# Head attention with weighted sums in column groups of TensorE and scores first in the iteration; tokens loaded once at the start

## The edit

In token attention the tokens are loaded by six transfers, issued first of all, into the residual, which the transposes now read too; the table and the weights follow on the same queue. The scale of the scores moves into the copy of the turned tokens, VectorE loses three operations per tile, and ScalarE gets one of them as a copy. In head attention v stands in the array (32 columns per head: 16 values, a one, zeros), the probabilities pass through, and four heads use four column groups; the sums come out turned, so that a copy on ScalarE and four transposes are added. The mask is added by 16 products that use 32 rows each in place of four. The order within an iteration changes on all engines: scores come first, and ScalarE's copies of other tiles stand ahead of the exponentials. Cut to its core:

```diff
+VCOLS = 32
...
-    k.causal = sb("causal", [P, P], BF16)
+    k.future = sb("future", [P, P], BF16)
+    k.futures = sb("futures", [P, 4, P], BF16)
...
+            dve.tensor_scalar(k.futures[:].rearrange("p c q -> p (c q)"), apart[:].rearrange("p c q -> p (c q)"),
+                              in_group_f[:, 0:1], MASKED, ALU.is_lt, ALU.mult)
...
-        xin, xT = sb("xin", [P, 2, D], F32), sb("xT", [P, 2, KD, P], F32)
-        mx, shift = sb("mx", [P, 2], F32), sb("shift", [P, 2], F32)
+        xT = sb("xT", [P, 2, KD, P], F32)
+        shift = sb("shift", [P, 2], F32)
         probs, total, recip = sb("probs", [P, 2, P], F32), sb("total", [P, 2], F32), sb("recip", [P, 2], F32)
         pT = sb("pT", [P, 2, P], F32)
-        scale = D ** -0.5
+
+        side_scale = D ** -0.25
+        LOADS = (0, 1, 2, 4, 8, 12, 16)
         block = k.block
-        DEPTH, FIRST = 4, 6
+        DEPTH, FIRST = 4, TILES
 
         @block.sync
         def _(sp):
-            def body(at):
-                if t := at(0):
-                    t.before(sp, S("ta_xT_turned"), 2)
-                    sp.dma_start(xin[:, t.par], k.io["x"][t.t, ::2, :]).then_inc(S(f"ta_xin{t.par}"), 16)
-                    sp.dma_start(k.h[:, t.t, :], k.io["x"][t.t, ::2, :]).then_inc(S(f"ta_xin{t.par}"), 16)
-            steps(sp, body, TILES, DEPTH, FIRST)
+            for j in range(len(LOADS) - 1):
+                of = slice(LOADS[j], LOADS[j + 1])
+                sp.dma_start(k.h[:, of, :], k.io["x"][of, ::2, :].rearrange("t p d -> p t d")).then_inc(S(f"ta_x{j}"), 16)
+            sp.wait_ge(S("init_made"), 1 + QV)
+            sp.dma_start(k.table1.rearrange("(p c) w -> p (c w)", p=P),
+                         k.init1[:].rearrange("p c w -> p (c w)")).then_inc(S("tables_set"), 16)
+            sp.dma_start(k.wqkv[:], k.io["wqkv"]).then_inc(S("weights_loaded"), 16)
...
+            sp.dma_start(k.shared_bf[:], k.io["shared"]).then_inc(S("weights_loaded"), 16)
...
-                    pe.wait_ge(S(f"ta_xin{t.par}"), t.lap() * 32 + 32)
+                    if t.const in LOADS:
+                        pe.wait_ge(S(f"ta_x{LOADS.index(t.const)}"), 16)
                     t.before(pe, S("ta_xT"), 2)
                     for c in range(KD):
-                        mm = pe.transpose(bank[t.par][:, c * P:(c + 1) * P], xin[:, t.par, c * P:(c + 1) * P], k.ident[:])
+                        mm = pe.transpose(bank[t.par][:, c * P:(c + 1) * P], k.h[:, t.t, c * P:(c + 1) * P], k.ident[:])
                     mm.then_inc(S("ta_xT_turned"), 1)
...
-                    act.copy(xT[:, t.par].rearrange("p c q -> p (c q)"), bank[t.par][:, 0:D]).then_inc(S("ta_xT"), 1)
+                    act.activation(xT[:, t.par].rearrange("p c q -> p (c q)"), bank[t.par][:, 0:D], ACT.Copy, scale=side_scale
+                                   ).then_inc(S("ta_xT"), 1)
+                if t := at(2):
+                    t.made(act, S("ta_pT_turned"))
+                    t.before(act, S("ta_out"), 2)
+                    act.copy(pT[:, t.par], bank[4 + t.par][:, 0:P]).then_inc(S("ta_pT"), 1)
                 if t := at(1):
                     t.made(act, S("ta_shift"))
                     t.before(act, S("ta_pT_turned"), 2)
+                    t.before(act, S("ta_recip"), 2)
                     act.activation(probs[:, t.par], bank[2 + t.par][:, 0:P], ACT.Exp, bias=shift[:, t.par:t.par + 1],
-                                   scale=scale, accum_out=total[:, t.par:t.par + 1]).then_inc(S("ta_probs"), 1)
+                                   accum_out=total[:, t.par:t.par + 1]).then_inc(S("ta_probs"), 1)
...
-                    t.before(dve, S("ta_shift"), 2)
-                    dve.tensor_reduce(mx[:, t.par:t.par + 1], bank[2 + t.par][:, 0:P], AX.X, ALU.max).then_inc(S("ta_max"), 1)
+                    t.before(dve, S("ta_probs"), 2)
+                    dve.tensor_reduce(shift[:, t.par:t.par + 1], bank[2 + t.par][:, 0:P], AX.X, ALU.max, negate=True
+                                      ).then_inc(S("ta_shift"), 1)
...
-                if t := at(2):
-                    t.made(dve, S("ta_pT_turned"))
-                    t.before(dve, S("ta_out"), 2)
-                    dve.tensor_copy(pT[:, t.par], bank[4 + t.par][:, 0:P]).then_inc(S("ta_pT"), 1)
                 if t := at(4):
                     t.made(dve, S("ta_stats"))
                     settle(dve, S("settled_dve"))
-                    dve.bn_aggr(k.agg[:, t.par], k.stats[:, t.par]).then_inc(S("ta_mv"), 1)
+                    dve.bn_aggr(k.mv[:, t.t, :], k.stats[:, t.par]).then_inc(S("ta_mv"), 1)
...
+            ve = sb("ve", [P, 1], F32)
             with pool.Fori(0, TILES) as t:
+                pool.wait_ge(S("ta_mv"), t + 1)
+                pool.tensor_tensor(ve[:], k.mv[:, t, 1:2], k.eps[:, 1:2], ALU.add).then_inc(S("ta_ve"), 1)
                 pool.wait_ge(S("ta_ve"), t + 1)
-                pool.tensor_tensor(k.rstd[:, bass.ds(t, 1)], k.mv[:, t, 1:2], k.nhalf[:], ALU.pow)
+                pool.tensor_tensor(k.rstd[:, bass.ds(t, 1)], ve[:], k.nhalf[:], ALU.pow).then_inc(S("ta_rstd"), 1)
+                pool.wait_ge(S("ta_rstd"), t + 1)
...
-        v = sb("v", [P, 2, HEADS, HEAD + 1], F32)
+        v = sb("v", [P, 2, HEADS, VCOLS], F32)
...
+        oT = sb("oT", [P, GROUPS, P], F32)
...
-                for g in range(GROUPS):
-                    pe.matmul(bank[B_S + g][:].rearrange("p (n q) -> p n q", n=4), k.ident_bf[:],
-                              bc(k.causal[:].unsqueeze(1), [P, 4, P]), start=False, stop=True, skip_group_check=True
-                              ).then_inc(S("ha_scores"), 1)
+                for c in range(4):
+                    for g in range(GROUPS):
+                        rows = slice(g * QROWS, (g + 1) * QROWS)
+                        mm = pe.matmul(bank[B_S + g][:].rearrange("p (n q) -> p n q", n=4)[:, :, c * QROWS:(c + 1) * QROWS],
+                                       k.futures[rows, c], bc(k.ident_bf[rows, rows].unsqueeze(1), [QROWS, 4, QROWS]),
+                                       start=False, stop=c == 3, skip_group_check=True)
+                        if c == 3:
+                            mm.then_inc(S("ha_scores"), 1)
...
-                    head = 4 * g + n
-                    mm = pe.matmul(bank[B_O][:, head * (HEAD + 1):(head + 1) * (HEAD + 1)], pT[:, g, n * P:(n + 1) * P],
-                                   v[:, t.par, head], start=True, stop=True)
+                    mm = pe.matmul(bank[B_O][n * VCOLS:(n + 1) * VCOLS, g * P:(g + 1) * P], v[:, t.par, 4 * g + n],
+                                   pT[:, g, n * P:(n + 1) * P], start=True, stop=True, tile_position=(0, n * VCOLS),
+                                   skip_group_check=True)
                 mm.then_inc(S("ha_out"), 1)
+
+            def turn_out(t):
+                t.made(pe, S("ha_oT"))
+                for g in range(GROUPS):
+                    mm = pe.transpose(bank[B_O][:, g * P:(g + 1) * P], oT[:, g], k.ident[:])
+                mm.then_inc(S("ha_out_turned"), 1)
 
             def body(at):
                 e, f, s, p, r, c_ = (at(n) for n in range(6))
-                if p:
-                    turn_probs(p, 0)
                 if s:
                     scores(s)
+                if c_:
+                    c_.made(pe, S("r0_hi"))
+                    for d in range(KD):
+                        mm = pe.matmul(bank[B_ZT][:, LOGITS], z2T[:, c_.par, d], k.gate[:, d], start=d == 0, stop=d == KD - 1)
+                    mm.then_inc(S("r0_logits"), 1)
+                if r:
+                    turn_out(r)
                 if f:
                     f.made(pe, S("ha_z"))
                     f.before(pe, S("ha_zT"), 1)
...
                     mm.then_inc(S("r0_z2T_turned"), 1)
                 if p:
                     weigh(p, 3)
-                if r:
-                    r.made(pe, S("r0_hi"))
-                    for d in range(KD):
-                        mm = pe.matmul(bank[B_ZT][:, LOGITS], z2T[:, r.par, d], k.gate[:, d], start=d == 0, stop=d == KD - 1)
-                    mm.then_inc(S("r0_logits"), 1)
+                if s:
+                    turn_probs(s, 0)
...
                 e, f, s, p, r, c_ = (at(n) for n in range(6))
+                if c_:
+                    c_.made(act, S("r0_z2T_turned"))
+                    c_.before(act, S("r0_lo"), 2)
+                    act.copy(z2T[:, c_.par].rearrange("p c q -> p (c q)"), bank[B_ZT][:, 0:D]).then_inc(S("r0_z2T"), 1)
+
+                    act.copy(k.zhi[:, :, bass.ts(c_.t, P)], bank[B_ZT][:, 0:D].rearrange("p (c q) -> p c q", c=KD)
+                             ).then_inc(S("r0_hi"), 1)
+                if r:
+                    r.made(act, S("ha_out"), 4)
+                    r.before(act, S("ha_out_turned"), 1)
+                    act.copy(oT[:].rearrange("p g q -> p (g q)"), bank[B_O][:]).then_inc(S("ha_oT"), 1)
                 if p:
                     copy_probs(p, 0)
+                if s:
```

(116 more changed lines are left out.)

17 lines of the change are left out of this document (2 added, 15 removed).

## The program it belongs to

```python
# token attention: every second token of x, q = k = v = x, no weights
x = x[:, :, ::2, :]
scores = einsum('bsqd,bskd->bsqk', x, x) / sqrt(256)
h = einsum('bsqk,bskd->bsqd', softmax(scores), x)
# head attention: 16 heads of 16, causal over the 128 tokens of a tile
z = layernorm(h)
q, k, v = z @ Wq + bq, z @ Wk + bk, z @ Wv + bv
scores = (einsum('bqhd,bkhd->bhqk', q, k) + mask) / sqrt(16)
h = h + einsum('bhqk,bkhd->bqhd', softmax(scores), v)
# then a mixture of 32 experts (top 4, sigmoid gate of layernorm(h)),
# a causal attention of one head, and a mixture of 8 experts (top 2)
```

## Baseline

| | |
|---|---|
| time, median of 3 | 765.47 us (762.79 to 765.51) |
| profiled execution | 763.75 us, its span 761.7 us |
| TensorE, products / weight loads | 621.5 us (82%) / 559.3 us (73%) busy |
| VectorE | 487.6 us (64%) |
| ScalarE | 354.7 us (47%) |
| GpSimd | 329.9 us (43%) |

### Its profile

The page is one execution under the profiler, slowest core; times in us unless marked ns, Lnnn a source line. Parts: engine busy times, 40 slices in busy tenths (PEclk is TensorE's granted clock), DMA queues, the critical chain, the costliest instruction groups (busy, mean ns, idle before and its releaser), DMA issues.

```text
span 761.7 us, 15594 instructions
## 1 busy us (share of the span) xinstructions
PE 621.5 (82%) x4737; PEld 559.3 (73%) x4737; DVE 487.6 (64%) x1616; ACT 354.7 (47%) x867; POOL 329.9 (43%) x351
## 2 busy tenths in 40 slices
PE   2869999999998476662399995089999999999994
PEld 2648988888887455552288773079999999999993
DVE  0854678777787686774389997145648557475461
ACT  1427777676665112542144442153726538356260
POOL 1220053535344441554025777532545555465513
PEclk9979999999997587998599997579999999999998
DMA  5499810000000033663374741214264352552412
GB/s 169 149 351 368 313 53 34 31 9 11 6 11 11 8 98 89 180 200 112 110 248 125 142 98 56 77 50 132 50 146 151 45 155 60 130 158 42 97 10 33
DMA packets 58336, 82.24 MB, mean 108 GB/s; under 512 B 14918, under 2 KB 46882, under 8 KB 56240
## 3 DMA queue, kind: packets, MB, share of 16 engines
q1 hardware_dynamic: 43056, 62.57, 26.7%
q0 software_dynamic: 14080, 17.15, 10.9%
q10 hardware_dynamic: 1152, 1.94, 0.9%
HBM read 46.13 MB, written 42.32 MB: 116 GB/s over the span
## 4 chain that ended last, share of the span: by engine, by line
PE 37%; DVE 6%; issue 4%; POOL 2%; DMA 2%; ACT 0%; SPq 0%; POOLq 0%; DVEq 0%
PE psum L1594 15%; PE psum L1618 15%; PE psum L1218 2%; PE psum L1633 2%; POOL table L1476 1%; PE psum L1231 1%; DMA m_slots<-table 1%; DVE la_statsa L1289 1%; DVE la_ac L1401 1%; DVE la_ac L1397 1%; DVE residual L1415 1%; DMA table<-la_pay,la_to 1%; DMA la_ac<-shares 1%; PE psum L1611 0%; PE psum L1211 0%
## 5 line engine op out<-in xcount | busy, mean ns | idle before, releaser
L1572 POOL DMA_INDIRECT out<-m_yw,m_slots x48 | 73.6, 1533 | 94.9 <-DVE m_yw L1728 82.9
L797 POOL DMA_INDIRECT rows<-ha_row,ha_to x64 | 64.7, 1011 | 95.3 <-DVE ha_row L689 74.8
L1618 PE MATMUL psum<-m_w2h,m_hh 128*128 128x256 f32 x320 | 92.4, 289 | 0.0
L1618 PE MATMUL psum<-m_w2h,m_hl 128*128 128x256 f32 x320 | 90.2, 282 | 0.0
L1618 PE MATMUL psum<-m_w2l,m_hh 128*128 128x256 f32 x320 | 90.1, 282 | 0.0
L1736 DVE TENSOR_TENSOR m_hl<-m_hf,m_hh 128x644 fp32r<-128x644 f32 x64 | 53.1, 829 | 40.2 <-ACT m_hh L1682 38.3
L1561 POOL DMA_INDIRECT m_x<-z,m_slots x48 | 57.2, 1191 | 45.2 <-DMA m_slots<-table 33.0
L1676 ACT ACTIVATE m_hf<-psum 128x644 f32<-128x644 f32 x64 | 45.1, 704 | 65.0 <-PE psum L1594 65.0
L547 ACT ACTIVATE ha_probs<-psum,ha_shift 128x128 f32<-128x128 f32 x256 | 73.2, 382 | 0.0
L459 PEld LDWEIGHTS psum<-ha_v,ha_pT 128*128 128x128 f32 x512 | 66.6, 203 | 2.6 <-issue 2.0
L459 PE MATMUL psum<-ha_v,ha_pT 128*128 128x17 f32 x512 | 66.6, 263 | 0.1
(11 more groups left out here) (267 smaller groups left out, 1565.8 us busy)
## 6 DMA issues: line engine op xcount, KB each, us to landing
raw<-in_w SPq DMA_DIRECT2D x16, 1024.0 KB, 5.0
rows<-zeros SPq DMA_DIRECT2D x4, 2176.0 KB, 16.7
shares<-zeros SPq DMA_DIRECT2D x4, 2048.0 KB, 17.1
la_ac<-shares SPq DMA_DIRECT2D x16, 512.0 KB, 4.7
m_x<-rows SPq DMA_DIRECT2D x20, 272.0 KB, 3.1
m_raw<-in_moe SPq DMA_DIRECT2D x20, 192.0 KB, 2.4
ta_xin<-in_x SPq DMA_DIRECT2D x16, 128.0 KB, 2.2
residual<-in_x SPq DMA_DIRECT2D x16, 128.0 KB, 2.2
```

Of the source, the lines that this page charges most:

```text
L797: pool.indirect_dma_start(out=k.rows0, out_offset=bass.IndirectOffsetOnAxis(ap=to[:, c_.par, n:n + 1], axis=0), in_=row[:, c_.par], in_off ...
L1572: pool.indirect_dma_start(out=k.out, out_offset=bass.IndirectOffsetOnAxis(ap=slots[0:n, c_.par, c, 0:1], axis=0), in_=yw[0:n, c, :], in_of ...
L1618: mm = pe.matmul(bank[B_Y + c % 2][0:n, 0:D], part[:, f, c * P:c * P + n], w[:, f], start=f == 0 and j == 0, stop=f == FC1 - 1 and j == 2)
```

## Measured

The edit saved 3.6% of the run time.

The changed kernel took 736.52 us (median of 5, 731.97 to 737.54) and the kernel before 764.02 us (median of 5, 758.46 to 765.51) beside it; the ratio is 0.9642, 95% interval 0.9613 to 0.9671. The profiled execution has a span of 730.0 us against 761.7; it was the fastest of the five (731.97 us), so that the two spans differ by 31.7 us where the medians differ by 27.5.

The account below looks back on a forecast made before the run. TensorE was taken to set head attention's pace before, with three engines near 8.5 us and 10.0 us per tile after. 765.5 less 27 (head attention), 7 (start) and 4 (token attention) gave 727 us, range 712 to 746.

Parts of the forecast that it names:

- The start: Token attention: with tokens loaded first, the first transpose starts near 5 us instead of 12.13, 7 us earlier, all on the path.
- Token attention: Token attention, some 1.7 us per iteration before: fewer VectorE operations should give back about 4 us more.
- TensorE sets head attention's pace before: Head attention before the change: TensorE is the pacing engine, busy 173.64 of 183 us, 11.1 us per tile.
- The step: Head attention before: 175.1 us between gate exponentials over 15 gives 11.7 us a tile, of which TensorE 11.1.
- Column groups side by side: Head attention's weighted sums: column groups run side by side as row groups do, so 16 sums take 1.17 us.
- TensorE down to 8.3 us: Head attention: shorter sums and mask, plus four transposes, take TensorE's work per tile from 11.1 to about 8.3 us.
- The term for 16 sums: Head attention: the 16 weighted sums of a tile take 1.17 us, as the score products do, instead of 4.0.
- The base: Head attention before: TensorE's work per tile put at 11.1 us, from which the savings were subtracted.
- Three engines near 8.5 us, a pace of 10.0: Head attention after: TensorE 8.3, VectorE 8.6, ScalarE 8.8 us; handing work through single buffers makes a tile 10.0 us.
- 27 us from 16 tiles: Head attention: 1.7 us saved per tile over some 16 tiles makes 27 us.
- The order hides the scores: Head attention: the new order hides the time of the scores behind copies; no separate gain was given for it.
- The forecast's way to the other side: Head attention: column groups don't overlap, the TensorE-ScalarE exchange lengthens 1.5 us a tile, total 778 us; chance of slower 0.04.

## Afterwards

### Why the prediction was right about the gain and optimistic about its size

The forecast was 727 us (712 to 746); 736.5 us were measured, inside the range. A gain of 38 us was forecast; it came as 27.5 us between the medians and 31.7 between the profiled spans.

- **The start, forecast -7 us, right.** With the tokens loaded first of all, the first transpose began at 5.28 us in place of 12.13.
- **Token attention, forecast -4 us from fewer VectorE operations, right in size, the cause in part another.** From the first transpose to head attention's first tile it took 32.1 us in place of 36.6. Behind its first transpose TensorE of the kernel before waited another 2.5 us for tokens, and after the change it didn't wait for them at all; how the 4.5 us divide between the loads and VectorE's operations no run shows. The start and token attention put alone into the kernel before gave 747.3 us, 15.4 less, and brought head attention's first tile 13.8 us forward; in the full change it comes 11.4 us forward, 1.3 of the difference because the building of the mask's table delays the first transpose.
- **TensorE sets head attention's pace before, right by its busy time, but not alone.** It was busy 11.65 of 12.32 us in a steady tile (11.42 of 11.45 in the first), and waited 0.3 to 0.9 us for VectorE's routing in the later ones. With the order as before and the new start, sums and mask, TensorE's work fell to 9.87 us and a tile at full clock still took 12.4: there a way through VectorE is as long (its first row maximum stood ahead of the reciprocal of the sums in that run, 0.3 us of the way, where it stood behind it before). The step took 11.7 us for a tile, an average that holds the shorter first and last tiles too; that made TensorE's work 11.1 us, 0.5 too low.
- **Column groups side by side, right.** Four weighted sums took 0.43 us in place of 0.96 to 1.04, and four more in the same groups cost 0.21 us. The Trainium skill, "TensorE: Matmul & The Clock Gate", section "Why this matters for your kernels", gives a speedup of 2.38 times for three products with 32 columns of weights in distinct column groups, 512 columns passing through. Here four such products with 128 columns took 0.43 us and four over the whole array (of the query projection) 1.16 us, 2.7 times.
- **TensorE down to 8.3 us, mis-sized.** It went to 9.82 us. The mask fell to 0.40 us, as estimated. The term for 16 sums, 1.17 us, measured 4 x 0.43 = 1.7: of the 0.43 about 0.22 are paid once for each four, however many follow. The base was 0.5 too low, and TensorE's busy time fell by 1.83 us where 2.8 were forecast. By the rows it should have fallen by 2.2 (sums 3.9 to 1.7, mask 0.64 less, transposes 0.64 more); the remaining 0.4 is not accounted for.
- **Three engines near 8.5 us, a pace of 10.0, mis-sized.** The three were busy 9.82 (TensorE), 9.06 (VectorE) and 8.83 us (ScalarE); the pace came as 10.52 us, and it is no engine's total. It is a way round two engines: VectorE from the reciprocal of the sums to the queries (140.37 to 145.12 us in the trace), then TensorE from the ranks over the last probabilities, v, scores, mask and logits to the transposes of the sums (145.19 to 150.86), where the next reciprocal starts at 150.89: 4.8 + 5.7 = 10.5 us. Work on that way costs its full length: the old mask 0.60 us a tile for 0.64 more, an operation in the middle of VectorE's part 0.32 for 0.34. Work off it is free: a second ScalarE copy of the turned sums (0.60 us, ahead of the exponentials), and a VectorE operation of 0.28 us at the end of the iteration or behind the first row maximum, kept 10.5. Doubled sums cost 0.50 us for 0.84: two of the four groups lie on that way (0.42), the others fill TensorE's wait of 0.53 us for the queries, and TensorE is then busy 10.75 of 11.02 us, close to being the limit itself. The transposes of the sums, new in the change, lie on the way.
- **27 us from 16 tiles, mis-sized.** From the first to the last gate exponential 20.7 us were gained, and 1.05 lost up to the first, which now stands one iteration later; so head attention gave 19.7.
- **The order hides the scores, right, but priced at nothing by itself.** It was the condition of what the sums gained. With the new start, sums and mask but the order as before, the kernel took 756.8 us, where the variants of the changed kernel with free additions took 733.3 to 734.1 beside it: 23 us, some 6 of them because five tiles of 13.7 us or more ran in part at half clock (an estimate, against 12.6 us at full clock). It was 9.5 us slower than with the new start alone. The forecast's way to the other side was a longer exchange between TensorE and ScalarE; what the trace of that run shows is a way through VectorE, from the first row maximum to the chosen experts (6.3 us), and TensorE, from the ranks to the next mask (5.6 us), though the column groups did overlap. The new order and the new mask with the old sums gave 744.5 us, 2.9 less than the new start alone, and a tile of 11.35 us, with TensorE busy 10.77 of it.

**The main cause**, then: TensorE's shorter work counts only together with the new order. Of the 31.7 us between the profiled spans, 11.4 are the start and token attention (15.4 us by the medians when put in alone) and 19.7 are head attention, where a tile fell from 12.32 to 10.52 us. The new order and the short mask, with the old sums, give 0.97 us of these 1.80, and the short sums on top of them 0.83; with the order as before, short sums and mask gave nothing (12.4 us a tile at full clock), as TensorE then waited 1.5 to 1.8 us a tile for the routing, against 0.5 us for the queries in the changed kernel. The new order also puts the exponentials right behind the first row maximum (0.03 us after it, against 1.05 us with the order as before) and ScalarE's copies into the time of the scores. Which of the moves within the order does it was not tested.

The Trainium skill, "TensorEngine Tiling (Array Packing)", section "Performance Considerations", says that after a fourfold speedup of TensorE the copies out of PSUM may become the bottleneck. Here only the sums became faster, from 1.04 to 0.43 us for four, and 0.60 us more of such copies per tile left the pace at 10.51 us.

The pace of the run with the order as before grew from 11.3 to 12.7 us over the first six tiles, at full clock and with 9.8 us of TensorE work in each. So did that of the kernel before, from 11.5 to 12.7. In the trace of the former VectorE's part of the way grew from 5.7 to 6.6 us; one piece of it is an addition of 128x32 numbers that took 0.18 us in the first of these tiles and 0.63 in the sixth, when it started beside an addition on GpSimd. How much of the growth this explains stays open, as no run moved GpSimd's work.

### What to carry to other kernels

When an engine is relieved, its busy total may stop being the bound: follow the way from one iteration to the next through all engines, and price the change by what it adds to or takes from that way. A shorter operation can be worth nothing, or less, until the order of the iteration is changed with it; test each without the other. To find such a way, place one small operation at several points and see where the pace moves.

### What the runs showed of the hardware that was not expected

- With the order as before TensorE was busy some 80% of a tile (9.87 of 12.40 us) with waits of up to 1.75 us for the routing, and from 142 us on its granted clock averaged 0.88 in most tiles, which means half clock (1.2 GHz) for a part of each; a tile then took 13.8 us. In the changed kernel, busy 9.81 of 10.50 us, the clock stood at 1.00. The waits stand beside the lower clock, but they are not shown to be its cause: with the new order and the old sums, TensorE busy 10.77 of 11.35 us, one tile ran in part at half clock too:

```profile
200.00:204.00 4.00, 3.36 (x65) 2.96 (x64) 2.46 (x9) 2.90 (x9) 3.00 (x3) 1.00 0.03 5
204.00:208.00 4.00, 4.00 (x25) 4.00 (x25) 4.00 (x15) 2.44 (x10) 2.32 (x3) 0.61 0.09 29
208.00:212.00 4.00, 4.00 (x23) 3.94 (x23) 2.10 (x13) 1.86 (x7) 0.00 (x0) 0.53 0.00 0
```

- The first tiles of head attention run at a lower clock. In the changed kernel TensorE did nothing for 5.8 us between the stages (to 37.91 us); the granted clock was then 0.50, came back to 0.91, and was 0.50 again some 12 us later:

```profile
38.00:42.00 4.00, 3.54 (x16) 3.14 (x17) 0.86 (x3) 0.37 (x1) 0.63 (x1) 0.50 1.11 361
...
50.00:54.00 4.00, 3.28 (x12) 2.50 (x11) 1.18 (x3) 1.87 (x7) 0.72 (x1) 0.50 1.05 409
```

- In the kernel before a VectorE addition of 128x32 numbers took 0.65 us where it started 0.17 us into an addition on GpSimd, and ended 0.06 us after that one; where the two started within 0.02 us of each other it took 0.18. Over six tiles of the steady part the two cases alternate, and with them the tile: 12.7 us with the long addition, 12.0 with the short one:

```profile
150.07 0.76 POOL L785 TENSOR_TENSOR residual<-residual,bv 128x256 f32 x1
150.24 0.65 DVE L626 TENSOR_TENSOR ha_biased<-ha_gate,bias 128x32 f32<-128x32 f32 x1
```
